# A two-layer attention-like CIN tower: the fourth weighted sums, the weights W, the gathers and the last outputs change places

### What does this kernel compute?

```python
# e: 40 table rows of 32 values for each of B = 512 samples -> (512, 40, 32)
def cin(inputs, params):                       # F0 = 40 fields, K = 32
    res, outs = inputs, []
    for wq, wk, wv, cw in params:              # two layers: 40 -> 200 -> 200
        phi = einsum('bfk,bgk->bkfg', inputs * wk, res * wq)
        alpha = softmax(phi, axis=2)           # over the 40 fields f
        x = alpha * transpose(inputs * wv, (0, 2, 1))[:, :, :, None]
        out = einsum('bkc,cj->bjk', x.reshape(B, K, -1), cw[0])
        outs.append(out)
        res = out
    return concatenate(outs, axis=1).sum(axis=-1)      # (512, 400)
h = concatenate([cin(e, ...), dense_ctx], axis=1)
y = relu(relu(h @ W_top1 + b_top1) @ W_top2 + b_top2) @ W_top3
```

### Which lines change?

Five things. (1) xsum_of(., 3), the fourth part of the weighted sums, leaves the end of TensorE's turn and stands one turn later behind the transposes, so keep_xsum, the spill and load_block follow later. (2) W is made by VectorE with two scalar_tensor_tensor instructions, between the first-layer reciprocal and the third normalisation; GpSimd's two instructions for it are gone, and a_s has two buffers. (3) On GpSimd the two gathers of a turn stand behind the two scalings of x0 rather than ahead of them. (4) On ScalarE the first-layer exponential stands behind the first one of the second layer, and the two copies of the reciprocals are on either side of another exponential. (5) The last two quads' xsum goes from SBUF to its rows of last_x by ScalarE's queue and not through DRAM.

```diff
 # SyncE
             def turn(t, u, chunk=None):
...
-                if step:
-                    load_block(t + 1, chunk)
                 if by_dma:
                     store_rec(t - 1)
-                if step:
-                    load_cw(t + 1, chunk)
-                if by_dma:
                     load_rec(t - 1)
                 if live(t + 5):
                     load_er(t + 5)
+                if live(t - 2):
+                    spill(t - 2)
+                if step:
+                    sp.wait_ge(s["spilled"], t * 16 - 16)
+                    load_block(t + 1, chunk)
+                    load_cw(t + 1, chunk)
...
-                if live(t - 1):
-                    spill(t - 1)
...
             sp.wait_ge(s["x_summed"], QUADS - 1)
-            sp.wait_ge(s["spilled"], 16 * (QUADS - 1))
+            sp.wait_ge(s["spilled"], 16 * (QUADS - 2))
 # GpSimd
-            def make_w(t, u):
...
                 if live(t + 4):
                     make_abc(t + 4, u)
                     make_phi0(t + 4, u)
-                if live(t + 1):
-                    make_w(t + 1, 1 - u)
                 if live(t + 2):
-                    make_as(t + 2)
+                    make_as(t + 2, u)
                 if live(t):
                     make_vsel(t, u)
                     add_pair(t, u)
+                if live(t + 3):
+                    scale_x0(t + 3, 1 - u)
                 if fetched is not None:
                     fetch_some(t, u, *fetched)
-                if live(t + 3):
-                    scale_x0(t + 3, 1 - u)
 # VectorE
+            def make_w(t, u):
+                dve.wait_ge(s["amax_made"], t + 1)
+                if counts(5 * (t - 1)):
+                    dve.wait_ge(s["phi_made"], t * 5 - 5)
+                for h in range(KH):
+                    n = F * KL
+                    dve.scalar_tensor_tensor(
+                        out=wphi[:, u, h * n:(h + 1) * n].rearrange("p (f k) -> p f k", k=KL),
+                        in0=a_s[:, u, h * F:(h + 1) * F].unsqueeze(2).to_broadcast([P, F, KL]),
+                        scalar=a_max[:, h:h + 1], in1=mask.unsqueeze(1).to_broadcast([P, F, KL]),
+                        op0=ALU.subtract, op1=ALU.mult).then_inc(s["w_made"], 1)
...
-                if live(t + 2):
-                    max_a(t + 2)
+                if live(t + 1):
+                    max_a(t + 1, 1 - u)
+                    make_w(t + 1, 1 - u)
                 if live(t - 1):
                     norm(t - 1, 1 - u, 2)
                     norm(t - 1, 1 - u, 3)
 # ScalarE
-                if live(t + 3):
-                    exp_0(t + 3, 1 - u)
                 for r in range(Q):
                     if live(t):
                         exp_1(t, u, r)
-                    if r == 2 and live(t - 1) and not last_quad(t - 1):
-                        copy_rec(t - 1, 0)
-                        copy_rec(t - 1, 1)
+                    if r == 0 and live(t + 3):
+                        exp_0(t + 3, 1 - u)
+                    if r == 0 and live(t - 2):
+                        keep_xsum(t - 2)
+                        if isinstance(t, int) and t >= QUADS:
+                            move_rows(t - 2)
+                    if r in (2, 3) and live(t - 1) and not last_quad(t - 1):
+                        copy_rec(t - 1, r - 2)
                     if r == 2 and live(t + 1):
                         split_c(t + 1, 1 - u)
                 if live(t + 2):
                     keep_out0(t + 2)
                 if fetched is not None:
                     major_some(u, *fetched)
-                if live(t - 1):
-                    keep_xsum(t - 1)
 # TensorE
                 if step:
                     turn_step(t)
+                if live(t - 2):
+                    xsum_of(t - 2, u, 3)
                 if live(t - 1):
                     sums_of(t - 1, 1 - u, Q - 1)
...
                 if live(t - 1):
                     xsum_of(t - 1, 1 - u, 2)
-                    xsum_of(t - 1, 1 - u, 3)
```

More of the change, by code:

```diff
@@ L105, in cin_tower @@
         quad = cst[:, P + K:P + K + NB]
-        mask = sb("mask", [P, KL])
         mask8 = sb("mask8", [P, F8])
@@ L124, in cin_tower @@
         abc = sb("abc", [P, 2, 3, F])
-        a_s = sb("a_s", [P, KH * F])
+        a_s = sb("a_s", [P, 2, KH * F])
         a_max = sb("a_max", [P, KH])
-        a_m = sb("a_m", [P, KH * F])
         ends = sb("ends", [P, 2])
@@ L180, in cin_tower @@
         low0 = pR[:, 0, 2 * G + F:2 * G + 2 * F]
+        mask = pR[:, 1, 2 * G:2 * G + KL]
         names = """loaded_idx cw0_turned cw1_turned loaded loaded_top fetched zeroed const_step
-            ekf_kept e2_kept rows_stored e_turned e_kept er_loaded ea_loaded abc_made as_made amax_made am_made w_made
+            ekf_kept e2_kept rows_stored e_turned e_kept er_loaded ea_loaded abc_made as_made amax_made w_made
             vsel_made phi0_made guard_step phi0_shifted exp0_made sum0_made rec0_made x0_scaled x0_made
@@ L298, in load_block @@
                 q = t - LAG
-                if counts(q):
-                    sp.wait_ge(s["step_turned"], q)
                 sp.dma_start(xq[:], x_out[bass.ds(q - XB * chunk, 1), chunk * P:(chunk + 1) * P, :].rearrange(
@@ L338, in _ @@
             store_rows(0)
-            for t in range(-5, 1):
+            for t in range(-5, 3):
                 turn(t, t % 2)
@@ L343, in _ @@
             sp.dma_start(z0T[H:, 0, :], denseT[:]).then_inc(s["dense_moved"], 16)
-            loop(1, 22, None)
+            loop(3, 22, None)
             store_rows(1)
             loop(23, 32, None)
-            sp.wait_ge(s["spilled"], 16 * 32)
             sp.wait_ge(s["cw1_turned"], 16 * 14)
@@ L351, in _ @@
             loop(55, 64, 0)
-            sp.wait_ge(s["spilled"], 16 * 64)
             loop(65, 86, 1)
@@ L355, in _ @@
             loop(87, 96, 1)
-            sp.wait_ge(s["spilled"], 16 * 96)
             loop(97, 122, 2)
@@ L359, in _ @@
                 turn(t, t % 2, 2)
+            sp.wait_ge(s["step_turned"], QUADS - LAG + 1)
             load_block(QUADS + 1, 2)
@@ L363, in _ @@
             sp.wait_ge(s["x_summed"], QUADS - 1)
-            sp.wait_ge(s["spilled"], 16 * (QUADS - 1))
+            sp.wait_ge(s["spilled"], 16 * (QUADS - 2))
             for i in range(XB):
-                sp.dma_start(last_x[0:P - NB, i, :], x_out[i, (CHUNKS - 1) * P:B - NB, :]).then_inc(x_loaded[i // 4], 16)
+                sp.dma_start(last_x[0:P - 2 * NB, i, :], x_out[i, (CHUNKS - 1) * P:B - 2 * NB, :]
+                             ).then_inc(x_loaded[i // 4], 16)
             sp.wait_ge(s["y_kept"], 1)
@@ L391, in make_abc, with make_as @@
                                    w_row[:, 2:4, :], ALU.mult).then_inc(s["abc_made"], 1)
-            def make_w(t, u):
[L394 to L407, removed]
+            def make_as(t, u):
                 pool.wait_ge(s["ea_loaded"], t * 16 + 16)
-                if counts(t):
-                    pool.wait_ge(s["am_made"], t)
-                pool.tensor_tensor(a_s[:], ea[:], ws[:].rearrange("p h f -> p (h f)"), ALU.mult).then_inc(s["as_made"], 1)
+                if counts(t - 1):
+                    pool.wait_ge(s["w_made"], t * KH - KH)
+                pool.tensor_tensor(a_s[:, u, :], ea[:], ws[:].rearrange("p h f -> p (h f)"), ALU.mult).then_inc(s["as_made"], 1)
             def make_vsel(t, u):
@@ L485, in load_late @@
             def load_late():
-                pool.wait_ge(s["spilled"], 16 * QUADS)
-                pool.dma_start(last_x[P - NB:, :, :], x_out[:, B - NB:, :].rearrange("i b x -> b i x")
-                               ).then_inc(s["last_rows"], 16)
                 pool.wait_ge(s["x_summed"], QUADS)
@@ L508, in _ @@
             dve.memset(sel[:], 0.0).then_inc(k, 1)
-            dve.tensor_tensor(mask[:], delta[:, 0:KL], delta[:, KL:K], ALU.add).then_inc(k, 1)
+            dve.tensor_tensor(mask, delta[:, 0:KL], delta[:, KL:K], ALU.add).then_inc(k, 1)
             dve.tensor_reduce(mask8[:], ident.rearrange("p (f k) -> p f k", k=KL), AX_X, ALU.add).then_inc(k, 1)
@@ L516, in _ @@
             for h in range(KH):
-                dve.tensor_copy(sel[:, h, h:K:KH], mask[:]).then_inc(k, 1)
+                dve.tensor_copy(sel[:, h, h:K:KH], mask).then_inc(k, 1)
             dve.tensor_scalar(sgn[:], sgn[:], 2.0, -1.0, ALU.mult, ALU.add).then_inc(k, 1)
@@ L569, in make_c, with max_a @@
                 dve.tensor_tensor(c1[:], pO[:, 0:G], wq1_row[:], ALU.mult).then_inc(s["c_made"], 1)
-            def max_a(t):
+            def max_a(t, u):
                 dve.wait_ge(s["as_made"], t + 1)
                 if counts(t):
-                    dve.wait_ge(s["am_made"], t)
-                dve.tensor_reduce(a_max[:], a_s[:].rearrange("p (h f) -> p h f", h=KH), AX_X, ALU.max
+                    dve.wait_ge(s["w_made"], t * KH)
+                dve.tensor_reduce(a_max[:], a_s[:, u, :].rearrange("p (h f) -> p h f", h=KH), AX_X, ALU.max
                                   ).then_inc(s["amax_made"], 1)
```

(34 more changed lines are left out.)

### What does the profiler show before the change?

The page is one execution under the profiler, slowest core; times in us unless marked ns, Lnnn a source line. Parts: engine busy times, 40 slices in busy tenths (PEclk is TensorE's granted clock), DMA queues, the critical chain, the costliest instruction groups (busy, mean ns, idle before and its releaser), DMA issues.

```text
span 2870.3 us, 103300 instructions
## 1 busy us (share of the span) xinstructions
PE 2603.6 (91%) x42248; PEld 2061.7 (72%) x42248; DVE 1975.6 (69%) x1922; ACT 1698.6 (59%) x2240; POOL 2369.7 (83%) x1477
## 2 busy tenths in 40 slices
PE   0758988989999999999999999998999999999988
PEld 0547777767777777777777777776777777777766
DVE  1346777767776777767777776776777787777751
ACT  1346656656666666665666666655666666666641
POOL 6858999978888989987888998887888888888840
PEclk9989999999999999999999999999999999999999
DMA  3221111122122222222222222222222222222243
GB/s 90 83 66 54 53 49 54 50 67 56 53 61 70 69 66 72 61 66 85 65 75 64 73 63 69 69 60 78 76 62 76 68 68 72 66 75 65 70 125 82
DMA packets 204557, 197.06 MB, mean 69 GB/s; under 512 B 52397, under 2 KB 201489, under 8 KB 204474
## 3 DMA queue, kind: packets, MB, share of 16 engines
q1 hardware_dynamic: 197034, 186.64, 23.5%
q0 software_dynamic: 7296, 9.16, 1.6%
q10 hardware_dynamic: 144, 0.13, 0.0%
HBM read 141.48 MB, written 62.03 MB: 71 GB/s over the span
## 4 chain that ended last, share of the span: by engine, by line
PE 38%; POOL 36%; issue 11%; ACT 5%; DMA 4%; SPq 3%; DVE 1%; ACTq 0%; POOLq 0%; DVEq 0%
PE pO L892 10%; PE pF L867 9%; POOL x L434 8%; POOL pair L426 7%; POOL x L431 6%; POOL x L441 6%; PE pSX L915 6%; PE pSX L848 5%; POOL stage L375 4%; PE pF L819 4%; ACT ex L690 2%; SPq L366 2%; PE pSX L920 1%; ACT x L718 1%; POOL ex L375 1%
## 5 line engine op out<-in xcount | busy, mean ns | idle before, releaser
L690 ACT ACTIVATE ex<-pF 128x1600 f32<-128x1600 f32 x640 | 967.2, 1511 | 653.0 <-PE pF L867 652.3
L561 DVE TENSOR_TENSOR ex<-ex,pR 128x2000 f32<-128x2000 f32 x512 | 1121.2, 2231 | 133.8 <-PE pR L903 85.7
L867 PE MATMUL pF<-xphi,wphi 32*128 32x200 f32 x10240 | 618.8, 356 | 81.2 <-ACT ex L690 58.9
L892 PE MATMUL pO<-cw_sb,x0T 124*128 124x200 f32 (+1 forms) x3328 | 636.2, 342 | 1.3 <-ACT x0T L677 1.3
L892 PEld LDWEIGHTS pO<-cw_sb,x0T 124*128 124x128 f32 (+1 forms) x3328 | 557.9, 191 | 62.4 <-issue 60.3
L867 PEld LDWEIGHTS pF<-xphi,wphi 32*128 32x128 f32 x10240 | 422.4, 185 | 239.0 <-ACT ex L690 107.5
L441 POOL TENSOR_TENSOR x<-abc 128x1600 f32<-128x1600 f32 x128 | 368.5, 2879 | 247.9 <-PE pF L819 247.8
L546 DVE RECIPROCAL rec<-pSX 128x200 f32<-128x200 f32 x128 | 180.2, 1408 | 555.9 <-PE pSX L848 555.9
L426 POOL TENSOR_TENSOR pair<-ex 128x1600 f32<-128x1600 f32 x128 | 459.9, 3593 | 21.9 <-ACT ex L690 21.7
L434 POOL TENSOR_TENSOR x<-x,abc 128x1600 f32<-128x1600 f32 x128 | 462.4, 3613 | 10.0
L915 PE MATMUL pSX<-ex,vsel 128*32 128x200 f32 x8192 | 440.2, 333 | 0.0
(11 more groups left out here) (104 smaller groups left out, 2389.8 us busy)
## 6 DMA issues: line engine op xcount, KB each, us to landing
rec_bc<-r_rows SPq DMA_DIRECT2D x254, 200.0 KB
c_rows<-c SPq DMA_DIRECT2D x256, 100.0 KB
u<-c_rows SPq DMA_DIRECT2D x128, 200.0 KB, 2.4
cwq<-cw_b SPq DMA_DIRECT2D x96, 195.3 KB
x_scratch<-xsum SPq DMA_DIRECT2D x127, 125.0 KB, 2.8
xq<-x_scratch SPq DMA_DIRECT2D x96, 125.0 KB
r_rows<-rec SPq DMA_DIRECT2D x127, 50.0 KB, 1.9
e_rows<-ekf SPq DMA_DIRECT2D x8, 640.0 KB, 3.9
```

What stands on the lines that cost most here:

```text
L561: dve.tensor_tensor(ex[:, u, b, :, :], ex[:, u, b, :, :], pR[:, b % 2, 0:KH * G].unsqueeze(1).to_broadcast([P, Q, KH * G]), ALU.mult).then ...
L690: nc.scalar.activation(ex[:, u, :, r, :], pF[:, :, 0:KH * G], ACT.Exp).then_inc(s["exp_made"], 1)
L867: ins = pe.matmul(pF[:, b, h * G:(h + 1) * G], wphi[K * b:K * b + K, u, n:n + P], xphi[K * b:K * b + K, u, h * G:(h + 1) * G], start=True, ...
L892: ins = pe.matmul(pO[:, 0:G], x0T[0:n, ch, :], cw0_sb[0:n, ch, :], start=(ch == 0), stop=(ch == NCH - 1))
```

### How long did it take before?

| what | value |
|---|---|
| time, median of 3 runs (lowest to highest) | 2871.39 us (2868.8 to 2873.36) |
| the profiled execution: its time, its span | 2872.14 us, 2870.3 us |
| TensorE busy | 2603.6 us, 91% |
| GpSimd busy | 2369.7 us, 83% |
| VectorE busy | 1975.6 us, 69% |
| ScalarE busy | 1698.6 us, 59% |
| chain of waits, share by engine | PE 38%, POOL 36%, issue 11%, ACT 5% |
| TensorE in 2220 to 2740 us (no gathers) | 514.33 of 520 us |
| TensorE in 130 to 590 us and 830 to 1285 us (mostly gathers) | 390.22 of 460, 430.92 of 455 us |
| a turn without gathers around 2020 us (start of z0 to start of z0) | 20.00 us |
| a turn with gathers around 430 us (420.93 to 441.97, first gather to first gather) | 21.04 us |
| GpSimd for W: L397 and L403, one of each | 0.32 and 2.37 us |
| one gather, from issue to landing (median) | 2.4 us |
| ScalarE's two copies of gathered rows (L653, L654) | from 426.75 to 427.41 us |
| the 32 loads of last_x from x_scratch, each on SyncE's queue | about 1.3 us |

### Did it help?

Run time went up by 4.1%.

The kernel after takes 2988.72 us (median of 4 runs, 2985.58 to 2995.09) against 2871.71 us for the kernel before (median of 4 runs): the ratio is 1.0412, with a 95% interval of 1.040 to 1.0425. It is slower by 117 us. The profiled execution took 2985.58 us and spans 2983.7 us.

A forecast was written before the change was run, and what follows sets the result against it. The prediction took TensorE to bound turns without gathers (20.00 us) and GpSimd those with gathers (21.04 us). It summed 2871 + 27 (gather pairs) + 10 (z0's wait) - 3 (tail) = 2905 us, range 2835 to 2935.

The forecast's parts named there:

- Direction: Whole kernel: slower, 2905 us against 2871; chances 0.70 slower by over 0.2%, 0.06 within 0.2%, 0.24 faster by over 0.2%.
- the wait for the gathers: Odd gather turns: ScalarE waits for that turn's own gathers, copying x0T about 3 us later than TensorE could use it.
- A pair of gather turns becomes about 40 + 3 = 43 us: Gather turns: a pair takes about 43 us against 42.1, so 30 pairs cost 27 us instead of saving 62.
- z0 has to wait 0.2 to 0.4 us because W delays c: VectorE: W, about 1.5 us, delays c; TensorE waits in turns with 0.1 to lose; 68 turns cost about 10 us.
- GpSimd's freed time alone is worth up to 62 us: Gather turns: taking W's 2.69 us and the gathers' place off GpSimd's path saves up to 1.04 us in each of 60.
- The tail saves about 3 us, since the loads of last_x no longer wait for the last spill: Kernel's end: loads of last_x no longer wait for the last spill, saving about 3 us.
- The rival that was named: Gathers land before ScalarE's copies, z0's wait is hidden, all turns take 20 us: about 2810 us; faster by over 0.2%: 0.24.

### Why was the prediction right in its mechanism and wrong in its size?

The change made the kernel 117 us slower (2988.7 against 2871.7 us), and the main cause is that ScalarE in nearly every odd gather turn waits for gathers which now are issued behind GpSimd's scalings, in the same turn: 29 waits, 140 us in total, none before. TensorE stands still behind each of these waits, and then works for some microseconds at half its clock. With that wait alone taken away, by issuing all four gathers of a pair in the even turn, the changed kernel took 2822.9 us, 166 us less, and 49 us less than before the change.

- **Direction, and the wait for the gathers: right.** The prediction said that the second gather would be issued some 1.3 us behind the scaling, land 2.4 us later and hold up ScalarE's copies of x0T (the transposed x0) and TensorE's first logit product by about 3 us. The trace shows the issue 1.4 us behind the scaling's end (440.72 against 439.29), the copy of the gathered rows 4.0 us after that issue, and a gap of 3.87 us on TensorE. So from issue to use the gather took 1.6 us more than the 2.4 us that the prediction had for it. Moving the gathers alone in the old kernel gave 2949.8 us, 78 us more than before, with the same wait 30 times.

- **"A pair of gather turns becomes about 40 + 3 = 43 us": this term was mis-sized, and this is the step that failed.** A pair took 46.1 us. Its 40 held (40.4 in the kernel with all four gathers in the even turn, which has no wait), the wait cost 3.4 us, and 2.4 us were left out altogether: behind the gap TensorE ran at half its clock (granted clock 0.54, a 2.64 us contraction took 4.54 us). With 3.5 us of useless matmuls in the gap the clock stayed at 1.00, a pair took 43.8 us, and the kernel was 48 us faster, 2940.9 us, with more work in it. The prediction treated TensorE's idle time as if it cost only itself. In the gather turns before the change that was so: TensorE idled 1.16 us ahead of its transposes, and the granted clock behind it stayed at 1.00 (in 418 to 440 us). But the same trace also has a gap of 3.65 us, at 1871 us, with a granted clock of 0.53 in the 3.6 us behind it. Before the change a pair took 42.3 us, so the term was 26 pairs times 3.9 us, 101 us, where the prediction had 27 us for 30 pairs.

- **"z0 has to wait 0.2 to 0.4 us because W delays c": right in its net cost, but W's place was worth more than that.** Here c is the first layer's output times weights of the second layer, out0 ScalarE's copy of that output, made behind c, and z0 what TensorE works out from the copy at the start of a turn. TensorE waits for that copy 108 times, 0.49 us in the mean, 53 us in all (2 us before); turns without gathers went from 20.02 to 20.20 us, where the prediction's 10 us for 68 turns are 0.15 us each. W took 1.67 us against an estimate of 1.5. But with the gathers in the even turn and W made behind c as well, turns fell to 19.6 us and the kernel took 2754.9 us, 68 us less than with the gathers moved alone. So the 20.0 us, against which the prediction said that a turn had 0.1 us to lose, were not TensorE's bound in the new order: W's place took back the shorter turn that the rest of the change made possible, and 0.2 us more. Which part of the rest makes it shorter, no run shows.

- **"GpSimd's freed time alone is worth up to 62 us": not as the change is ordered.** GpSimd waits 547 us for the second exponential of the second layer, against 21.7 us before, since it is now ready before ScalarE is. With the gathers put back ahead of the scalings and the rest left changed the kernel took 2981.0 us: the path from the transposes over the second exponential, the pair sum, gathers and scalings back to the transposes is 21.6 us, and behind TensorE's 1.5 us gap in it the clock fell in two turns of three, which then took 23.2 to 23.6 us. The gathers don't fit there in the new order; nor do they behind the scalings, unless a turn lies between them and ScalarE's copies.

- **"The tail saves about 3 us, since the loads of last_x no longer wait for the last spill": right in the wait, a third of its size.** From the last reciprocal to the end the kernel takes 9.2 us less. Before, TensorE stood still for 8.15 us ahead of the transposes of last_x: GpSimd's load of the last quad's rows could only be issued behind the spill, and landed 11.6 us later. Now these rows come straight from SBUF, and TensorE waits 0.4 us. The other loads had to be faster for that as well: before, TensorE, late as it was, still waited 0.96 us for the last four of the 32. They now take 17.95 us on SyncE's queue and not 52.39, and carry 120 rows and no longer 124. The Trainium skill, "DMA: Bandwidth & Descriptors", section "Why a DMA increments its semaphore by 16 and not by 1", says that a transfer runs on the largest number of DMA engines up to 16 that divides its slowest dimension on both sides; by that rule, an estimate, it would be 15 for 120 rows and 4 for 124. The trace's 17.95 against 52.39 us goes the same way; no run here changed the rows alone, so that this is the reason is argued, not shown.

- **The rival that was named**, gathers landing in time and a hidden wait of z0, at about 2810 us, did not come about. In the kernel that gathers in the even turn the gathers do land in time, by their place and not because GpSimd runs ahead, and it took 2822.9 us; its wait of z0 is not hidden.

What stays open: some 18 us of the loss lie outside the 52 turns, mostly around the ends of the gather blocks. 13.5 us of them go when the gathers are moved into the even turn (1255.2 us for these stretches against 1268.7), so they hang on the gathers too; the rest no run took apart. Nor did a run show why the clock falls behind some gaps of 1.5 us and not behind others.

### What carries over to other kernels?

Before work is moved to the end of a producer's turn, look for who waits for it in the same turn. The engine that consumes it executes its instructions in order, so all that stands behind its wait is late too: here the copies of x0T stood behind the copies of the gathered rows. Price a new idle gap on TensorE at its length and the slower matmuls behind it, from rows of the same kernel behind such a gap. When an engine is relieved, ask which wait it then runs into: here all of GpSimd's freed time went into the wait for an exponential that the same change had moved back.

### What did the runs show of the hardware?

- Behind a TensorE gap of 3.87 us the granted clock was 0.54 for 9.8 us. Behind one of 1.53 us it was 0.64 for 4.7 us, and so in two turns of three, while in the third, behind 1.52 us, it was 1.00; behind gaps of 1.16 us in the kernel before it was 1.00. With the 3.87 us gap filled by matmuls it was 1.00.
- A float32 matmul call of 124x200 is two matmuls in the trace, 0.352 us a call at full clock (7.04 us for 20).
- One scalar_tensor_tensor of 128x640 with its mask read from PSUM took 0.878 us on VectorE. GpSimd's tensor_tensor of 128x1280 for the same W took 2.37 us.
- 32 loads took 17.95 us on the issuing queue with 120 rows each, and 52.39 us with 124.
